# Recurrent layer with a gated FFN: own-half scan moved behind phase 3, GpSimd work moved to VectorE

### What is the reference?

```python
xn = layernorm(x)
# linear recurrent unit, 256 complex states
A = mag * exp(1j * theta); gamma = sqrt(clip(1 - mag * mag, 0))
Bu = gamma * (B @ xn)                   # per token
h[t] = A * h[t - 1] + Bu[t]             # scan over 4096 tokens
s = Re(C @ h) + D * xn
# gated FFN on routed tokens
routed = sigmoid(xn @ w_router + b_router) > 0.5
h_ = xn + ((rmsnorm(xn) * norm1_w) @ wv + bv) @ wo
h2 = rmsnorm(h_) * norm2_w
mlp = (silu(h2 @ w_gate) * (h2 @ w_up)) @ w_down
out = x + s * silu(where(routed, h_ + mlp, xn))
```

### Which lines change?

Five things differ. R_bf holds sqrt(gamma) times R (a second Sqrt), and the rotation of Bu uses R_bf, not the f32 table. All of the rotation, of the casts of x to bf16 in the Bu passes and of the multiplications by the inverse deviation runs on VectorE. The rotation and scan of the own half are issued on VectorE after phase 3 of the first subblock. The 16 chunks of h1 in phase 3 are all made by VectorE, through one temporary that ScalarE has to have read before the next chunk. The end-of-table products are computed when the table is built. Buffers are placed anew to make this possible.

```diff
@@ -238,6 +238,7 @@
     ts2("vector", sm(C_GAM), sm(C_GAM), -1.0, 1.0, AL.mult, AL.add)
     mk_v = tsc("vector", sm(C_GAM), sm(C_GAM), 0.0, AL.max, inc=sV)
     wait("scalar", sV, mk_v)
+    act(sm(C_GAM), sm(C_GAM), AF.Sqrt)
     mk_gam = act(sm(C_GAM), sm(C_GAM), AF.Sqrt, inc=sS)
     act(sm(C_TH), sm(C_TH), AF.Exp)
     mk_th = op("scalar", lambda E: E.copy(sm(C_S1), sm(C_TH)), inc=sS)
@@ -291,6 +292,17 @@
         tsc("vector", R_bf[:, (2 * g) * T:(2 * g + 1) * T], Rre[g], gam, AL.mult)
         tsc("vector", R_bf[:, (2 * g + 1) * T:(2 * g + 2) * T], Rim[g], gam,
             AL.mult)
+    for g in range(NG):
+        a, b = Rre[g][:, T - 1:T], Rim[g][:, T - 1:T]
+        c, d = Rre[g][:, 1:2], Rim[g][:, 1:2]
+        pre, pim, t1 = smc(28 + 2 * g), smc(28 + 2 * g + 1), smc(C_T1)
+        tt("vector", pre, a, c, AL.mult)
+        tt("vector", t1, b, d, AL.mult)
+        tt("vector", pre, pre, t1, AL.subtract)
+        tt("vector", pim, a, d, AL.mult)
+        tt("vector", t1, b, c, AL.mult)
+        tt("vector", pim, pim, t1, AL.add)
+        tsc("vector", pim, pim, -1.0, AL.mult)
     milestone("vector")
 
     xb = [arF(64 + 8 * i, T) for i in range(2)]
@@ -455,10 +467,11 @@
     cp("vector", smc(C_BS + 2), ps[3][:, 1:2])
     mk_bsum = cp("vector", smc(C_BS + 3), ps[3][:, 3:4], inc=sV)
 
-    upl = [arF(32 + 8 * i, T) for i in range(4)]
-    cpl = [arF(64 + 8 * i, T) for i in range(4)]
+    upl = [arF(8 * i, T) for i in range(4)]
     xbh = [arF(112 + 4 * i, TS) for i in range(2)]
     xbf_s = [arB(136 + 2 * i, TS) for i in range(2)]
+    rotA = arF(76, T)
+    rotB = arF(128, T)
 
     def bu_pass(src, mbc, rbc, mk_ps_free):
         wait("sync", sG, sG.v)
@@ -470,18 +483,18 @@
             mkt = {}
             mkg_cast = {}
             if qp == 1:
-                wait("sync", sG, sG.v)
+                wait("sync", sV, sV.v)
             for k in range(NK):
                 sl = k % 2
                 if k >= 2:
-                    wait("sync", sG, mkg_cast[k - 2])
+                    wait("sync", sV, mkg_cast[k - 2])
                 mk_x = dma("sync", sX[sl], xbh[sl],
                            src[k * 128:(k + 1) * 128, c0:c0 + TS])
-                wait("gpsimd", sX[sl], mk_x)
+                wait("vector", sX[sl], mk_x)
                 if k >= 2:
-                    wait("gpsimd", sT, mkt[k - 2])
-                mkg_cast[k] = cp("gpsimd", xbf_s[sl], xbh[sl], inc=sG)
-                wait("tensor", sG, mkg_cast[k])
+                    wait("vector", sT, mkt[k - 2])
+                mkg_cast[k] = cp("vector", xbf_s[sl], xbh[sl], inc=sV)
+                wait("tensor", sV, mkg_cast[k])
                 for pl in range(4):
                     for q in range(2):
                         mkt[k] = mm(ps[pl * 2 + q][:, :],
@@ -499,72 +512,43 @@
                     cp("vector", upl[di][:, cc:cc + 512], ps[pl * 2 + q][:, :])
             mk_free = milestone("vector")
             wait("tensor", sV, mk_free)
-            mk_stt = {}
             for di in range(4):
-                mk_stt[di] = stt("vector", upl[di][:, c0:c0 + TS],
-                                 mbc[:, c0:c0 + TS], smc(C_BS + di),
-                                 upl[di][:, c0:c0 + TS], AL.mult, AL.add,
-                                 inc=sV)
-            for di in range(4):
-                eng = "vector" if di % 2 == 0 else "gpsimd"
-                if eng == "gpsimd":
-                    wait(eng, sV, mk_stt[di])
-                tt(eng, upl[di][:, c0:c0 + TS], upl[di][:, c0:c0 + TS],
+                stt("vector", upl[di][:, c0:c0 + TS], mbc[:, c0:c0 + TS],
+                    smc(C_BS + di), upl[di][:, c0:c0 + TS], AL.mult, AL.add)
+                tt("vector", upl[di][:, c0:c0 + TS], upl[di][:, c0:c0 + TS],
                    rbc[:, c0:c0 + TS], AL.mult)
         mk_v = milestone("vector")
-        mk_g = milestone("gpsimd")
-        return mk_free, mk_v, mk_g
-
-    pAT2 = arF(120, T)
-
-    def rotate(src, dst, mks=()):
+        return mk_free, mk_v
+
+    def rotate_scan(init_cols):
         for g in range(NG):
-            eng = "vector" if g == 0 else "gpsimd"
-            for mk_s, mk_sem in mks:
-                wait(eng, mk_sem, mk_s)
-            scr = pAT if g == 0 else pAT2
-            ur, ui = src[2 * g], src[2 * g + 1]
-            cr, ci = dst[2 * g], dst[2 * g + 1]
-            tt(eng, scr, ur, Rre[g], AL.mult)
-            tt(eng, cr, ui, Rim[g], AL.mult)
-            tt(eng, cr, scr, cr, AL.subtract)
-            tt(eng, scr, ur, Rim[g], AL.mult)
-            tt(eng, ci, ui, Rre[g], AL.mult)
-            tt(eng, ci, scr, ci, AL.add)
-
-    def scans(data, out, init_cols):
-        mkv = None
-        for g in range(NG):
+            Rr = R_bf[:, (2 * g) * T:(2 * g + 1) * T]
+            Ri = R_bf[:, (2 * g + 1) * T:(2 * g + 2) * T]
+            ur, ui = upl[2 * g], upl[2 * g + 1]
+            tt("vector", rotA, ur, Rr, AL.mult)
+            tt("vector", rotB, ui, Ri, AL.mult)
+            tt("vector", rotA, rotA, rotB, AL.subtract)
+            tt("vector", rotB, ui, Rr, AL.mult)
+            tt("vector", ui, ur, Ri, AL.mult)
+            tt("vector", rotB, rotB, ui, AL.add)
             magc = smc(C_MAG + g)
-            for ri in range(2):
+            for ri, dsrc in ((0, rotA), (1, rotB)):
                 i = 2 * g + ri
                 ini = init_cols[i] if init_cols else 0.0
-                mkv = op("vector",
-                         lambda E, o=out[i], d1=data[i], mc=magc, iv=ini:
-                         E.tensor_tensor_scan(o, mc.broadcast_to([128, T]), d1,
-                                              iv, AL.mult, AL.add),
-                         inc=sV)
-        return mkv, mkv
+                op("vector",
+                   lambda E, o=upl[i], d1=dsrc, mc=magc, iv=ini:
+                   E.tensor_tensor_scan(o, mc.broadcast_to([128, T]), d1,
+                                        iv, AL.mult, AL.add),
+                   inc=sV)
 
     pmark("P0bu_nb")
-    wait("gpsimd", sV, mk_bsum)
+    wait("vector", sV, mk_bsum)
     mk_ps0 = milestone("vector")
-    nb_free, nb_fv, nb_fg = bu_pass(xNB.ap(), mnb_bc, rnb_bc, mk_ps0)
-    rotate(upl, cpl, mks=((nb_fv, sV), (nb_fg, sG)))
-    mk_rotg = milestone("gpsimd")
-    wait("vector", sG, mk_rotg)
-    mk_snb_v, _ = scans(cpl, upl, None)
+    nb_free, nb_fv = bu_pass(xNB.ap(), mnb_bc, rnb_bc, mk_ps0)
+    rotate_scan(None)
     for g in range(NG):
-        a, b = Rre[g][:, T - 1:T], Rim[g][:, T - 1:T]
-        c, d = Rre[g][:, 1:2], Rim[g][:, 1:2]
-        pre, pim, t1 = smc(C_S1), smc(C_S2), smc(C_T1)
-        tt("vector", pre, a, c, AL.mult)
-        tt("vector", t1, b, d, AL.mult)
-        tt("vector", pre, pre, t1, AL.subtract)
-        tt("vector", pim, a, d, AL.mult)
-        tt("vector", t1, b, c, AL.mult)
-        tt("vector", pim, pim, t1, AL.add)
-        tsc("vector", pim, pim, -1.0, AL.mult)
+        pre, pim = smc(28 + 2 * g), smc(28 + 2 * g + 1)
+        t1 = smc(C_T1)
         ge_r = upl[2 * g][:, T - 1:T]
         ge_i = upl[2 * g + 1][:, T - 1:T]
         gi_r, gi_i = smc(C_GI + 2 * g), smc(C_GI + 2 * g + 1)
@@ -579,15 +563,13 @@
     milestone("vector")
 
     pmark("P0bu_own")
-    mk_gin = milestone("vector")
-    ow_free, ow_fv, ow_fg = bu_pass(xT.ap(), m_bc, r_bc, nb_free)
-    rotate(upl, cpl, mks=((ow_fv, sV), (ow_fg, sG), (mk_gin, sV)))
-    mk_rotg2 = milestone("gpsimd")
-    wait("vector", sG, mk_rotg2)
-    scans(cpl, upl, [smc(C_GI + i) for i in range(4)])
-    for i in range(4):
-        cp("vector", g_bf[:, i * T:(i + 1) * T], upl[i])
-    milestone("vector")
+    ow_free, ow_fv = bu_pass(xT.ap(), m_bc, r_bc, nb_free)
+
+    def lru_tail_own():
+        rotate_scan([smc(C_GI + i) for i in range(4)])
+        for i in range(4):
+            cp("vector", g_bf[:, i * T:(i + 1) * T], upl[i])
+        milestone("vector")
 
     h_pl = [arF(4 * k, TS) if k < 8 else arF(64 + 4 * (k - 8), TS)
             for k in range(NK)]
@@ -600,8 +582,8 @@
     t6a = arF(112, 512)
     t6b_ = [arF(114, 512), arF(116, 512)]
     t6g = arF(118, 512)
-    xb3 = [arF(0, TS), arF(4, TS)]
-    t3 = arF(8, TS)
+    xb3 = [arF(64, TS), arF(68, TS)]
+    t3 = arF(72, TS)
     xb4 = arF(132, TS)
     hsq4 = [arB(140, TS), arB(138, TS)]
     t5 = [arF(136, 512), arF(138, 512)]
@@ -617,23 +599,19 @@
         fence()
         mk_h1 = {}
         mk_t3u = {}
-        t3e = {"vector": t3, "gpsimd": arF(12, TS)}
         for k in range(NK):
             sl = k % 2
-            eng = "vector" if sl == 0 else "gpsimd"
-            esem = ENG_SEM[eng]
             if k >= 2:
-                wait("sync", esem, mk_t3u[k - 2])
+                wait("sync", sV, mk_t3u[k - 2])
             mk_x = dma("sync", sX[sl], xb3[sl], xT[k * 128:(k + 1) * 128, c0:c0 + TS])
-            wait(eng, sX[sl], mk_x)
-            if k >= 2:
-                wait(eng, sS, mk_h1[k - 2])
-            tb = t3e[eng]
```

(15 more changed lines are left out.)

### What does the profiler show before the change?

One profiled execution on the slowest core, in us unless ns is written; L12 is line 12 of the kernel. 1 busy time (PEld: TensorE's weight loads), 2 busy tenths in 40 slices (PEclk: granted clock), 3 DMA queues, 4 the chain that ended last, 5 costly groups with the idle time before them and its releaser, 6 DMA issues.

```text
span 3771.8 us, 31656 instructions; the slowest of 8 cores (3735.2 to 3771.8 us)
## 1 busy us (share of the span) xinstructions
PE 2734.9 (73%) x11800; PEld 1161.9 (31%) x11800; DVE 1145.7 (30%) x1403; ACT 381.9 (10%) x458; POOL 614.7 (16%) x427
## 2 busy tenths in 40 slices
PE   0625532404893999999687882888599999967887
PEld 0101110102341444444233331333244444423333
DVE  5372345282054110110233345025201101144333
ACT  0303000002112000000000002111200000000000
POOL 0000144353110111111000014110111111110010
PEclk6856776757996999999898896998799999988898
DMA  2404222315795777777668774776888877678766
GB/s 45 156 23 156 89 89 69 110 39 91 76 140 123 78 78 74 74 76 79 92 97 119 105 102 121 69 101 99 135 78 78 79 76 74 64 113 113 112 100 99
DMA packets 735785, 348.16 MB, mean 92 GB/s; under 512 B 683394, under 2 KB 685458, under 8 KB 731538
## 3 DMA queue, kind: packets, MB, share of 16 engines
q0 software_dynamic: 679728, 178.28, 48.4%
q1 hardware_dynamic: 55906, 167.86, 14.4%
HBM read 490.79 MB, written 33.55 MB: 139 GB/s over the span
## 4 chain that ended last, share of the span: by engine, by line
PE 52%; DMA 21%; DVE 11%; issue 6%; PEld 3%; POOL 2%; POOLq 1%; ACT 1%; PEldq 1%; DVEq 1%; SPq 0%; ACTq 0%
PE ps L150 52%; DMA arena<-down_p 9%; DMA arena<-xT 4%; DVE arena L154 4%; PEld ps L150 3%; DMA arena<-xNB 3%; DMA arena<-wv_p 2%; DVE arena L174 1%; POOLq L118 1%; DVE arena L158 1%; DMA arena<-wo_p 1%; DMA arena<-up_p 1%; POOL arena L174 1%; ACT arena L171 1%; DVE arena L544 1%
## 5 line engine op out<-in xcount | busy, mean ns | idle before, releaser
L150 PE MATMUL ps<-arena 128*128 128x512 bf16 x11264 | 2542.5, 389 | 746.3 <-DMA arena<-wv_p 232.3
L150 PEld LDWEIGHTS ps<-arena 128*128 128x128 bf16 x11264 | 1111.5, 99 | 2178.0 <-issue 931.4
L154 DVE TENSOR_TENSOR arena<-arena,ps 128x512 bf16<-128x512 f32 (+1 forms) x304 | 209.1, 688 | 1271.4 <-ACT arena L171 1128.0
L154 DVE TENSOR_TENSOR arena<-arena,m_bc 128x512 f32<-128x512 f32 (+1 forms) x112 | 127.0, 1134 | 808.5 <-PE ps L150 472.9
L171 ACT ACTIVATE arena<-arena 128x512 f32<-128x512 f32 (+4 forms) x135 | 146.9, 1088 | 1439.5 <-DVE arena L178 902.7
L144 POOL DMA_DIRECT2D arena<-gate_p x88 | 100.6, 1143 | 1131.3 <-PE ps L150 995.1
L154 DVE TENSOR_TENSOR arena<-arena 128x512 f32<-128x512 f32 (+8 forms) x227 | 245.7, 1082 | 34.4 <-DMA hspill<-arena 13.9
L171 ACT ACTIVATE arena<-ps 128x512 f32<-128x512 f32 x176 | 105.1, 597 | 1095.5 <-PE ps L150 1082.9
L144 POOL DMA_DIRECT2D arena<-down_p x64 | 85.9, 1343 | 786.2 <-PE ps L150 786.2
L150 PE MATMUL ps<-arena,ones_bf 128*1 128x512 bf16 x256 | 85.4, 469 | 133.7 <-ACT arena L171 100.5
L174 POOL CAST arena<-arena 128x1024 bf16<-128x1024 f32 x64 | 68.2, 1065 | 573.3 <-DMA arena<-xNB 461.0
(11 more groups left out here) (58 smaller groups left out, 575.1 us busy)
## 6 DMA issues: line engine op xcount, KB each, us to landing
arena<-xT SPq DMA_DIRECT2D x96, 512.0 KB, 4.8
arena<-gate_p POOLq DMA_DIRECT2D x88, 512.0 KB, 6.3
arena<-up_p POOLq DMA_DIRECT2D x88, 512.0 KB, 8.4
arena<-down_p POOLq DMA_DIRECT2D x64, 704.0 KB, 9.6
arena<-xT SPq DMA_DIRECT2D x16, 1024.0 KB, 5.0
arena<-xNB SPq DMA_DIRECT2D x16, 1024.0 KB, 5.1
arena<-xNB SPq DMA_DIRECT2D x32, 512.0 KB, 4.5
arena<-wv_p POOLq DMA_DIRECT2D x32, 512.0 KB, 6.3
```

Source lines behind the costliest of these rows:

```text
L150: E.matmul(o, l, r, start=a, stop=b), inc=inc)
L154: E.tensor_tensor(o, a, b, al), inc=inc)
```

### How fast was the old version?

| what | value |
|---|---|
| time, median of 2 runs | 3775.41 us (3772.05 to 3778.76) |
| profiled execution, its own time | 3773.35 us |
| its span, slowest core | 3771.8 us (8 cores: 3735.2 to 3771.8) |
| PE busy | 2734.9 us (73%) |
| DVE busy | 1145.7 us (30%) |
| POOL busy | 614.7 us (16%) |
| ACT busy | 381.9 us (10%) |
| chain that ended last | PE 52%, DMA 21%, DVE 11%, issue 6% |

### What happened to the run time?

Change in run time: -2.2%.

The changed kernel takes 0.9777 of the time of the kernel before, 95% interval [0.9741, 0.9813]: of 3775.4 us that is 84 us less, about 3691 us. The gain is clear of the scatter, but the interval reaches from 1.9% to 2.6%, so it does not settle whether the gain is above 2%. (The ratio, like every time in this document, leaves out executions in which a die ran at a lower clock; among the others the changed kernel lay between 3676 and 3712 us.) The profiled execution took 3689.26 us; its slowest core spans 3687.7 us, the eight cores 3653.5 to 3687.7 us.

A forecast was written before the change was run, and what follows sets the result against it. Until phase 3's matmuls the kernel was taken as a serial chain with TensorE mostly waiting; 62.6 + 11 + 13 + 4 + 8 - 6 = 93 us less gave 3682 us, range 3662 to 3710.

The forecast's parts named there:

- all 62.6 us: Before phase 3: own half's rotation, scan and cast leave the serial chain for VectorE beside wv matmuls, 62.6 us less.
- The neighbour half's rotation: Stays on the chain; twelve products on VectorE alone take about 28 us where six took 39.1, 11 us less.
- the shorter cast: Passes over x: casts on VectorE instead of GpSimd save 13 us over eight rounds in four half passes.
- the work at their ends: Ends of the four half passes over x: about 4 us less.
- 0.42 us off each round of two buffers: Passes over x: cast 1.07 us on GpSimd, faster on VectorE; about 0.42 us off each round, 13 us in all.
- h1 and the earlier weights: Phase 3: h1 64 us against 58, but weights issued at once; net 4 us less per subblock, 8 in two.
- loads disturbed by VectorE's tail: Weight loads beside VectorE's deferred work are disturbed: 6 us set against the gains.
- its first term: Phase 3: h1 serial, 64 us against 58, weights issued at once where TensorE waited 8.7; 8 us less in two subblocks.
- the way in which the time would have ended at 3710 us: VectorE's 52 us tail delays wv loads and casts bring nothing; about 3710 us; chances 0.18 within 2%, 0.02 slower.

### Why was the prediction right?

The forecast was 3682 us, 93 us less; measured were 84 by the ratio and 88 by the mean span of the cores, all of it ahead of the first wo load, which came 89.0 us earlier.

**Main cause: the own half's rotation, scan and cast left the serial chain.** Before the change they held TensorE idle for 62.6 us; now VectorE does them beside the wv matmuls. The two stretches, kernel before and changed kernel, each on its slowest core (window, its length, then busy time of PE, PEld, DVE, ACT and POOL, granted clock, DMA share, GB/s):

```profile
760.98:823.62 62.64, 0.00 (x0) 0.00 (x0) 61.59 (x14) 0.00 (x0) 36.26 (x6) 0.50 0.00 0
```

```profile
802.83:854.66 51.83, 46.67 (x201) 20.17 (x206) 50.35 (x20) 10.08 (x14) 6.85 (x6) 0.95 0.66 61
```

With them put back ahead of phase 3, all on VectorE, the kernel took 0.9891 of the kernel before instead of 0.9777, and the first wo load moved back from 920.2 to 970.0 us. So the later place gives 50 of the 89 us by which that load comes earlier. The prediction took off all 62.6 us at once; 10.8 of them are not from the place, but from the work being shorter on VectorE alone (51.8 us).

**The neighbour half's rotation: right, 11 us forecast, 10.8 measured** (57.2 to 46.4 us with its scans). The reason given, that VectorE and GpSimd slow each other, held: with one group put back on GpSimd, VectorE's products went from 2.3 us to 5.5 us on average, and the stretch grew by 9.6 us. The Trainium skill, SBUF — State Buffer, section Who interferes with whom, says that a VectorE instruction with two SBUF inputs contends with a GpSimd instruction that reads SBUF, and that the one to come second waits for the whole of the other. The trace agrees: in the kernel before, GpSimd's first product began 0.03 us ahead of VectorE's, which ended 2.1 us after it, and GpSimd's second ended 4.4 us after that, so they took turns:

```profile
557.28 4.49 POOL L154 TENSOR_TENSOR arena<-arena 128x2048 f32<-128x2048 f32 x1 [1.31 <-DVEq L184]
557.31 6.62 DVE L154 TENSOR_TENSOR arena<-arena 128x2048 f32<-128x2048 f32 x1 [0.26 <-DVEq L184]
561.92 6.36 POOL L154 TENSOR_TENSOR arena<-arena 128x2048 f32<-128x2048 f32 x1
```

A pair of products, one on each engine, took 6.5 us that way, and two on VectorE alone 4.7 us.

**The passes: size right, reason half wrong.** For the two passes over x in each half, 13 us were forecast for the shorter cast and 4 for the work at their ends. The stretches give 16.9 us: -3.8 and -4.5 us in the second passes and -1.5 at the end of the last, read directly; -2.9 up to the first eviction (+0.8, less 3.7 us by which that pass begins later, for the small products that moved there); and -4.2 in the -18.3 (less 10.8 for the rotation and 3.3 for the same small products). But the step "0.42 us off each round of two buffers" was not what paid in the end: with the casts put back on GpSimd alone, the first passes became 2.2 and 3.3 us longer, the second passes 2.8 and 3.8 us shorter, and the first wo load stayed (918.7 against 920.2 us). So a right sum for the passes was partly luck. GpSimd can cast while VectorE still works on the pass before; what had kept it from that before the change was its own share of the products, queued ahead of the casts. GpSimd's timeline before the change shows the cast following the product at once:

```profile
488.17 3.31 POOL L154 TENSOR_TENSOR arena<-arena 128x1024 f32<-128x1024 f32 x1 [1.29 <-DVE arena L166]
491.61 3.03 POOL L174 CAST arena<-arena 128x1024 bf16<-128x1024 f32 x2
```

**Phase 3: two terms too large, and they cancelled by luck.** The forecast was 8 us less over both subblocks for h1 and the earlier weights, and 6 us more for loads disturbed by VectorE's tail (the deferred rotation, scan and cast). From the first h1 product to the first wo load the first subblock has 183.0 us before and after, the second 183.0 and 181.9. In the first subblock h1 grew from 58.3 to 65.4 us, not to 64; the rest fell from 124.7 to 117.6 us, 7.1 where the prediction counted on about 10.

The step that the prediction left out of its first term is what the earlier weight loads meet. They are now issued together with h1's first loads of x. Before the change no load of x in this stretch took more than 5.6 us to land; now the longest takes 6.3 to 6.8 us on six cores, where h1 lasts 64.1 to 64.5 us, and 10.9 and 11.8 us on the other two, where h1 waits for it and lasts 68.5 and 69.5. On one of these two:

```profile
747.39 1.23 DVE L154 TENSOR_TENSOR arena<-arena,rr_bc 128x1024 f32<-128x1024 f32 x1
755.45 1.22 DVE L154 TENSOR_TENSOR arena<-arena,m_bc 128x1024 f32<-128x1024 f32 x1 [6.84 <-DMA arena<-xT]
```

No run shows the weights issued later with all else equal, so that they are the cause of the late loads is argued, not shown.

The disturbance by the tail was small: behind h1 the stretch took 117.6 us with it, 116.2 without its rotation and scan, and 115.8 with the whole tail ahead of phase 3, so at most 2 us and not 6. The cores of the changed kernel scatter from 114.7 to 122.6, and in the two variants that keep the tail in the later place (casts, or one group of the neighbour half's rotation, back on GpSimd) the mean was 116.8 and 116.0 us. GpSimd's issues of wv loads took 1.14 us beside VectorE's products and scans, and 1.21 at most; only beside the tail's casts was one longer, 1.68 us on one core of the changed kernel and up to 2.09 in those variants. The same section of that page of the Trainium skill says as much of descriptors issued by GpSimd: casts and copies can starve them, products of two tensors do not. The trace agrees, at a price below 1 us here:

```profile
854.02 5.13 DVE L174 CAST g_bf<-arena 128x2048 bf16<-128x2048 f32 x4
```

```profile
858.23 1.68 POOL L144 DMA_DIRECT2D arena<-wv_p  x1 [6.21 <-PE ps L150]
```

So the way in which the time would have ended at 3710 us did not come about: VectorE's tail delayed the wv loads by no more than 2 us on average, and the passes did not keep their length.

### What carries over to other kernels?

Read from the consumer's side when a result is needed: 52 us of rotation, scan and cast cost no more than 2 us once they stood beside a stretch of matmuls that the engine had no part in, and this was found by asking who reads the result, not how fast it is made. Splitting elementwise work between VectorE and GpSimd can be slower than leaving all of it to VectorE; compare the mean time of one product with the other engine idle before splitting. And a moved operation takes its place in another queue: a cast that is faster on VectorE gained nothing, because it then stood behind VectorE's other work. A load that may start earlier meets other loads: the first loads of x took up to 11.8 us beside the early weights, 5.6 at most before.

### What did the runs show of the hardware that was not expected?

VectorE and GpSimd together were slower than VectorE alone: twelve products of 128x2048 f32 took 39.1 us shared in the kernel before, one engine after the other in turns, and 28.3 us on VectorE alone (12 times 2.29 us and the gaps between them). A scan of 128x2048 takes 4.4 us, 1.9 times a product, and four of them with eight products and four sums and differences beside GpSimd's load issues left those at 1.14 us. A cast from f32 to bf16 beside such an issue did not: over the changed kernel and its variants, ten issues of wv loads took 1.4 to 2.09 us, and each of the ten overlapped a cast.
